# Two-expert layer: all rows to their first expert, then on to the second, with transposed loads

**Trace summary.** One profiled execution on the slowest core, in us unless ns is written; L12 is line 12 of the kernel. 1 busy time (PEld: TensorE's weight loads), 2 busy tenths in 40 slices (PEclk: granted clock), 3 DMA queues, 4 the chain that ended last, 5 costly groups with the idle time before them and its releaser, 6 DMA issues.

```text
span 739.2 us, 19598 instructions
## 1 busy us (share of the span) xinstructions
PE 591.0 (80%) x5149; PEld 393.1 (53%) x5150; DVE 540.2 (73%) x1243; ACT 393.7 (53%) x856; POOL 416.7 (56%) x368
## 2 busy tenths in 40 slices
PE   5768779994656556999986769999998999999940
PEld 3423324441214434776654647777776877768830
DVE  3977887745989988677982637767776888888825
ACT  4611133424966237577882446666666776667720
POOL 4325994002751400777787777777776666775650
PEclk9969889997996558899998969999999999999985
DMA  7911154899800000111112223332232245642329
GB/s 272 304 65 58 58 170 130 161 160 161 261 0 0 2 1 0 45 49 48 49 43 82 83 64 82 82 84 74 81 85 58 72 125 161 175 123 69 84 58 298
DMA packets 95522, 73.52 MB, mean 99 GB/s; under 512 B 9140, under 2 KB 86889, under 8 KB 95490
## 3 DMA queue, kind: packets, MB, share of 16 engines
q1 hardware_dynamic: 86402, 56.21, 29.6%
q0 software_dynamic: 9088, 16.94, 6.8%
HBM read 36.90 MB, written 38.04 MB: 101 GB/s over the span
## 4 chain that ended last, share of the span: by engine, by line
PE 29%; issue 24%; DVE 13%; POOL 12%; DMA 4%; ACT 1%; POOLq 0%; SPq 0%; ACTq 0%; DVEq 0%
PE bank L1227 9%; PE bank L1228 7%; PE bank L1229 7%; POOL rows_by_token L507 5%; POOL rows_by_expert L492 5%; POOL misc L481 2%; DMA misc<-rows_by_token 2%; DVE region L1090 2%; PE bank L1417 2%; DMA region<-rows_by_expert 1%; PE bank L1406 1%; DVE st L924 1%; PE bank L1368 1%; DVE xres L919 1%; PE bank L1325 1%
## 5 line engine op out<-in xcount | busy, mean ns | idle before, releaser
L1227 PE MATMUL bank<-region 128*128 (+3 forms) x1384 | 329.8, 261 | 29.7 <-ACT region L690 14.6
L1228 PE MATMUL bank<-region 128*128 (+3 forms) x1384 | 329.1, 259 | 0.0
L1229 PE MATMUL bank<-region 128*128 (+3 forms) x1384 | 328.4, 259 | 0.0
L507 POOL DMA_INDIRECT rows_by_token<-region,tails x156 | 160.0, 1025 | 74.6 <-issue 37.7
L1227 PEld LDWEIGHTS bank<-region 128*128 128x128 f16 (+1 forms) x1384 | 136.8, 99 | 83.6 <-issue 43.5
L1229 PEld LDWEIGHTS bank<-region 128*128 128x128 f16 (+1 forms) x1384 | 138.1, 100 | 28.8 <-issue 3.6
L1228 PEld LDWEIGHTS bank<-region 128*128 128x128 f16 (+1 forms) x1384 | 137.8, 100 | 28.0 <-issue 4.0
L690 ACT ACTIVATE region<-bank,vec 128x256 f32<-128x256 f32 x312 | 130.9, 475 | 31.3 <-PE bank L1229 23.0
L1161 DVE CAST region<-region 128x512 f16<-128x512 f32 x156 | 81.6, 523 | 64.9 <-ACT region L690 64.2
L1166 DVE TENSOR_TENSOR region<-region 128x512 f16<-128x512 f32 x156 | 108.4, 695 | 10.8 <-issue 0.4
L492 POOL DMA_INDIRECT rows_by_expert<-region,idx x64 | 71.6, 1119 | 61.1 <-DVE tile_e L1067 41.9
(11 more groups left out here) (196 smaller groups left out, 808.5 us busy)
## 6 DMA issues: line engine op xcount, KB each, us to landing
rows_by_expert<-trash SPq DMA_DIRECT2D x78, 130.0 KB, 4.2
region<-rows_by_expert SPq DMA_DIRECT2D x78, 130.0 KB
misc<-rows_by_token SPq DMA_DIRECT2D x32, 256.0 KB, 4.4
weights_cut<-wprep SPq DMA_DIRECT2D x9, 512.0 KB, 3.0
region<-weights_cut SPq DMA_DIRECT2D x1, 4608.0 KB, 18.3
region<-in_adj SPq DMA_DIRECT2D x8, 512.0 KB, 7.8
xres<-in_x SPq DMA_DIRECT2D x8, 512.0 KB, 8.6
result<-xres SPq DMA_DIRECT2D x16, 256.0 KB
```

The source lines that it names most:

```text
L507: pool.indirect_dma_start(ys, bass.IndirectOffsetOnAxis(tails[:, at:at + 1].bitcast(i32), 0), yr[u][:, j * D:(j + 1) * D], None, bounds_ch ...
L1227: mm(o, lh, rh, start=start, stop=False)
L1228: mm(o, lh, rl, start=False, stop=False)
L1229: return mm(o, ll, rh, start=False, stop=stop)
```

**Old kernel.**

- measured, median of 3 (lowest to highest): 742.86 us (742.29 to 743.0)
- the profiled execution: 740.98 us, span 739.2 us
- busy: TensorE, VectorE, ScalarE, GpSimd: 591.0, 540.2, 393.7, 416.7 us
- VectorE, high part of 512 columns (L1161): 156 times, mean 523 ns
- VectorE, low part of 512 columns (L1166): 156 times, mean 695 ns
- GpSimd, scatters of the dispatch (L492): 128
- GpSimd, scatters of results (L507): 156, mean 1025 ns
- bytes moved by DMA: 73.52 MB
- last sum of the shared expert on VectorE (L1096), in the chain of waits: starts at 399.00 us, takes 0.69 us
- last products on TensorE: in the stage from 706 to 712 us; none from 712 us on

**Task.**

```python
x = x + _L0_gnn_ref(_layernorm(x, axis=-1), adj, ...)
x = x + _L0_ffn_ref(_layernorm(x, axis=-1), ...)
# _L0_ffn_ref, F = 512, E = 8, K = 2, gelu exact
shared = gelu(x @ W1s + b1s) @ W2s + b2s
rw = jax.nn.softmax(x @ Wr, axis=-1)
topw, topi = jax.lax.top_k(rw, K)
topw = topw / jnp.sum(topw, axis=-1, keepdims=True)
mask = jnp.sum(jax.nn.one_hot(topi, E, dtype=topw.dtype) * topw[..., None], axis=-2)
h = gelu(jnp.einsum('bsd,edf->bsef', x, W1p) + b1p)
priv = jnp.einsum('bsef,efd->bsed', h, W2p) + b2p
return shared + jnp.einsum('bsed,bse->bsd', priv, mask)
```

**Patch.** All rows now go to their first expert in one pass of 39 tiles, and to their second in another pass of 39. A dispatched row carries its float16 high and low parts, its place in the second pass, its two weights and its token. The first pass writes the row with its weighted result to the place of the second pass; the second adds its own result, and a scatter with addition puts the sum onto the output, where the residual with the shared expert was stored before. Tiles of both passes are loaded by a transposing DMA, straight into the layout that the up products read, in a ring of four. The rows with their tails are loaded by a second, plain DMA. The tile's address comes from a table, by a register load on SyncE. The gelu's result has two buffers, and the up products run two tiles ahead of the down products. The output has spare rows at its end, which take what padded rows add; they are cut off on return. The rows of the second half are made during the first half of the shared tiles, two groups of rows beside each shared tile.

```diff
-TILES = (2 * TOK // HALVES + E * (TR - 1)) // TR
-NR = HALVES * TILES
-STEP = 1
+TILES = (TOK + E * (TR - 1)) // TR
+PHASES = 2
 XGROUPS = ((0, 2), (2, 4), (4, 6), (6, BATCH))
-LATE = 34
-SUM0 = 24
-ROW = D + 2
+NR = PHASES * TILES
+RING4 = 4
+RCAP = TOK + TR
+SPARE = TILES - TOK // TR
+TAIL = 8
+PADS = E + SPARE
+AW = D + TAIL
+BW = AW + D
+AT, W1ST, W2ND, WHO = range(D, D + 4)
...
-        xs = nc.dram_tensor("rows_by_expert", (NR * TR, ROW), f32, kind="Internal").ap()
-        ys = nc.dram_tensor("rows_by_token", (2 * TOK, D), f32, kind="Internal").ap()
+        xs = nc.dram_tensor("first_rows", (E * RCAP + SPARE * TR, AW), f32, kind="Internal").ap()
+        xs2 = nc.dram_tensor("second_rows", (E * RCAP + SPARE * TR, BW), f32, kind="Internal").ap()
...
-            def load_rows(u, g, use):
-                sp.wait_ge(xr_t, use)
-                sp.wait_ge(tails_read, use)
-                sp.dma_start(xr[u].rearrange("p (j n) -> p j n", j=RB),
-                             xs[ds(g * TR, TR), :].rearrange("(j p) n -> p j n", p=P)).then_inc(xr_loaded[u], 16)
...
-            def load_y(u, n):
-                for k in range(2):
-                    sp.dma_start(yload[u][k].rearrange("p (b d) -> p b d", b=GB),
-                                 ys[ds(k * TOK + n * GB * P, GB * P), :].rearrange("(b p) d -> p b d", p=P)).then_inc(y_loaded[u], 16)
...
+            at = sp.alloc_register("row_at")
+            def row_at(table, n):
+                sp.reg_load(at, table[0:1, n:n + 1])
+                return sp.snap(at, min_val=0, max_val=E * RCAP + (SPARE - 1) * TR)
+            def rows_of(table, g, cols):
+                return table[ds(row_at(tile_row, g), TR), cols]
+            def load_first(i):
+                u, turn = i % RING4, i // RING4
+                if turn:
+                    sp.wait_ge(up_done, NSH + FC * (i - RING4 + 1))
+                sp.dma_start_transpose(xt_ring[u].rearrange("p (s n) -> p s n", s=2),
+                                       rows_of(xs, i, slice(0, D)).bitcast(f16)).then_inc(xt_loaded[u], 16)
+                if turn:
+                    sp.wait_ge(passed_on[u], 16 * RB * turn)
+                sp.dma_start(rows_b[u].rearrange("p (j n) -> p j n", j=RB)[:, :, 0:AW],
+                             rows_of(xs, i, slice(0, AW)).rearrange("(j p) n -> p j n", p=P)).then_inc(rows_loaded[u], 16)
+            def load_second(i):
+                u, turn = i % RING4, i // RING4
+                g = TILES + i
+                sp.wait_ge(up_done, NSH + FC * (TILES if i < RING4 else g - RING4 + 1))
+                sp.dma_start_transpose(xt_ring[u].rearrange("p (s n) -> p s n", s=2),
+                                       rows_of(xs2, g, slice(0, D)).bitcast(f16)).then_inc(xt_loaded[u], 16)
+                if turn:
+                    sp.wait_ge(added[u], 16 * RB * turn)
+                sp.dma_start(y_rows[u].rearrange("p (j n) -> p j n", j=RB),
+                             rows_of(xs2, g, slice(D, BW)).rearrange("(j p) n -> p j n", p=P)).then_inc(rows_loaded[u], 16)
...
+            for s in range(HALVES):
+                sp.wait_ge(dispatched[s], 16 * HB)
+            for i in range(RING4):
+                load_first(i)
+            for t in range(NT - 2, NT):
+                store(t)
+            for i in range(RING4, TILES):
+                load_first(i)
+            for u in range(RING4):
+                sp.wait_ge(passed_on[u], 16 * RB * len(range(u, TILES, RING4)))
+            for i in range(TILES):
+                load_second(i)
+            for u in range(RING4):
+                sp.wait_ge(added[u], 16 * RB * len(range(u, TILES, RING4)))
+            sp.wait_ge(stored, 16 * NT)
...
-            def give_back(u, g):
-                wait_alone(pool, y_out, g + 1 + RING, pool_tick)
-                wait_alone(pool, tails_read, g + 1, pool_tick)
...
-                    at = (g * RB + j) * 2
-                    pool.indirect_dma_start(ys, bass.IndirectOffsetOnAxis(tails[:, at:at + 1].bitcast(i32), 0),
-                                            yr[u][:, j * D:(j + 1) * D], None,
-                                            bounds_check=2 * TOK - 1, oob_is_err=False).then_inc(returned[u], 16)
...
+            def pass_on(i):
+                u = i % RING4
+                pool.wait_ge(y_out, i + 1 + RING)
                 for j in range(RB):
+                    row = rows_b[u][:, j * BW:(j + 1) * BW]
+                    pool.indirect_dma_start(xs2, bass.IndirectOffsetOnAxis(row[:, AT:AT + 1].bitcast(i32), 0),
+                                            row, None,
+                                            bounds_check=E * RCAP - 1, oob_is_err=False).then_inc(passed_on[u], 16)
+            def add_up(i):
+                u = i % RING4
+                pool.wait_ge(y_out, TILES + i + 1 + RING)
+                for j in range(RB):
+                    row = y_rows[u][:, j * AW:(j + 1) * AW]
+                    pool.indirect_dma_start(out, bass.IndirectOffsetOnAxis(row[:, WHO - D:WHO - D + 1].bitcast(i32), 0),
+                                            row[:, TAIL:AW], None, compute_op=ALU.add).then_inc(added[u], 16)
+            for s in range(HALVES):
+                pool.wait_ge(pay_l[s], HT)
+                pool.wait_ge(route_ready, s + 1)
+                for n in range(HB):
+                    dispatch(s, n)
+            for i in range(TILES):
+                pass_on(i)
+            pool.wait_ge(stored, 16 * NT)
+            for i in range(TILES):
+                add_up(i)
...
-            def weighted_out(u, g, free):
-                if free is not None:
-                    wait_alone(act, returned[u], free, act_tick)
-                wait_alone(act, down_done, NT + g + 1 + RING, act_tick)
+            def weighted_out(i, r, turn):
+                act.wait_ge(rows_loaded[r], 16 * (turn + 1))
+                wait_alone(act, down_done, NT + i + 1 + RING, act_tick)
+                row = rows_b[r].rearrange("p (j n) -> p j n", j=RB)
                 for j in range(RB):
-                    ins = nc.scalar.activation(yr[u][:, j * D:(j + 1) * D], bank[4 + u][:, j * D:(j + 1) * D], ACT.Copy,
-                                               scale=tails[:, ds(g * RB * 2 + 2 * j + 1, 1)])
+                    ins = nc.scalar.activation(row[:, j, AW:BW], bank[4 + r % 2][:, j * D:(j + 1) * D], ACT.Copy,
+                                               scale=row[:, j, W1ST:W1ST + 1])
                 ins.then_inc(y_out, 1)
+            def act_tile(ph, i, r, out_turn):
+                gelu_routed(ph, i, r % 2, r, 0)
+                if ph == 0 and out_turn is not None:
+                    weighted_out(i - 3, (r + 1) % RING4, out_turn)
+                gelu_routed(ph, i, r % 2, r, 1)
...
-            def combine(u, n, turn, whole):
-                v.wait_ge(y_loaded[u], 32 * turn)
-                acc = xres[:, ds(n * GB * D, GB * D)]
-                if whole:
-                    tt(acc, acc, yload[u][0], ALU.add).then_inc(y_used, 1)
-                v.wait_ge(y_used, n + 1)
-                tt(acc, acc, yload[u][1], ALU.add).then_inc(combined, 1)
...
+            def sum_out(i, r, turn):
+                g = TILES + i
+                v.wait_ge(rows_loaded[r], 16 * (len(range(r, TILES, RING4)) + turn + 1))
+                v.wait_ge(down_done, NT + g + 1 + RING)
+                row = y_rows[r].rearrange("p (j n) -> p j n", j=RB)
+                for j in range(RB):
+                    y = row[:, j, TAIL:AW]
+                    ins = stt(y, bank[4 + r % 2][:, j * D:(j + 1) * D], row[:, j, W2ND - D:W2ND - D + 1], y, ALU.mult, ALU.add)
+                ins.then_inc(y_out, 1)
+            def cut_tile(ph, i, r, out_turn):
+                g = ph * TILES + i
+                u = r % 2
+                cut_high(g, u, 0)
+                cut_low(g, u, 0)
+                if ph == 1 and out_turn is not None:
+                    sum_out(i - 3, (r + 1) % RING4, out_turn)
+                cut_high(g, u, 1)
+                cut_low(g, u, 1)
...
-            def routed_t(u, g, turn):
-                pe.wait_ge(xr_loaded[u], 16 * turn)
-                pe.wait_ge(xr_l, g + 1)
-                for j in range(RB):
-                    ins = transpose(bank[6 + u][:, j * P:(j + 1) * P], xr[u][:, j * ROW:j * ROW + D], ident[:, :])
-                ins.then_inc(xr_t, 1)
...
+            def routed_up(g, r, turn, e):
+                u = r % 2
+                pe.wait_ge(xt_loaded[r], 16 * (turn + 1))
+                x_ = (xt_ring[r][:, 0:TR], xt_ring[r][:, TR:2 * TR])
                 for c in range(FC):
-                    up_part(u, g, e, c)
-            def routed_down(u, g, number):
-                e = experts.of(number)
+                    if c % 2 == 0:
+                        pe.wait_ge(gelu_done, NSH + FC * (g - 1) + c + 2)
+                    l = (wall[:, ds(e * 2048 + W1S + c * P, P)], wall[:, ds(e * 2048 + W1L + c * P, P)])
```

(204 more changed lines are left out.)

445 lines of the change are left out of this document (173 added, 272 removed).

**After the run.** Run time went up by 34.1%.

The change makes the kernel slower: 995.45 us (994.62 to 996.97) against 742.58 us (740.95 to 743.0) for the kernel before in the same rounds, a ratio of 1.3413 with a 95% interval from 1.3387 to 1.3439. The prediction had the direction but stopped at 830 us and at most 900 us. The profiled execution has a span of 995.2 us against 739.2 before.

What follows compares the result with a forecast made beforehand. It took a SyncE wait loop over two tiles as the bound: 399 us, 5 for row splitting, 423 for both passes and 8 at the end, about 835. Predicted 830 us, 8 times in 10 between 757 and 900.

Steps and rivals of the forecast that it cites:

- the direction: Whole kernel: slower than the kernel before by over 0.2%, chance 0.79.
- The prediction's sum: Whole kernel: 399 us, 5 for added row splitting, 423 for both passes, 8 at the end; about 835 us.
- 399 us, its starting point: Start of the routed part, whose 78 tiles ran from about 399 to 712 us in the kernel before.
- the 8 us put for the end: End of the kernel: 8 us added after both passes, with the gap between the passes partly in it.
- this loop: SyncE: transposed load of i+1 waits behind the scatter of i-4, so up(i+1) hangs on up(i-1); 5.15, then 5.7 us a tile.
- 10.3 us a turn: First pass: up products, gelus, weighting, scatters, landing, register load and issue (0.4, guessed), transposed load; 10.3 us for two tiles.
- the two scatters with landing: GpSimd's part of the loop: two scatters issued one after the other 2.3 us, landing another 2.3.
- 11.4 us on a turn: Second pass: two cuts, 1.2 us, and weighting on VectorE join the chain, giving 5.7 us a tile.
- The tail behind the last tile: End of routed part: most of the 27 us for loading, adding and storing the sums goes away.
- the transposes on TensorE: Routed part: two transposes, 0.23 us of each 3.40 us tile, go away with their two cuts.
- 5 us for making the float16 parts ahead of the routing: Ahead of the routed part: the added splitting of rows costs 5 us.
- the other side: Routed part: chain fits in two tile times, below 7 us, TensorE stays the bound, about 670 us; faster had chance 0.20.

**Why the time rose by 253 us, and what the prediction had right and wrong.**

**The main cause.** SyncE issues its DMAs in the order of its program. Between two transposed loads, each of which only needs a free buffer, it waits until the tile four back has been scattered and has landed, because the plain load of the tile's rows reuses that slot. So the next up products hang on a chain through TensorE, ScalarE (in the second pass VectorE), GpSimd, two scatters, SyncE and the transposed load, once for every two tiles: 11.8 us a turn in the first pass, 17.0 in the second, or 5.9 and 8.5 us a tile, where TensorE had done a tile in 3.40. With nothing changed but the plain loads issued two places later, the kernel took 754.2 us in place of 995.5, and its span went from 995.2 to 758.8. With them one place later it took 828.2 us. The wait for the scatter stayed in both programs; what changed is only which load stands behind it.

**How the miss adds up.** The prediction's sum was 835 us; the span is 160 us longer. Of these, 25 lie ahead of the routed part (6.6 of them because 399 us, its starting point, was the last shared sum but one; the last had stood at 405.6), 30 in the first pass and 113 in the second, less the 8 us put for the end, which the second pass contains.

**Direction and mechanism: right.** The prediction named this loop before the kernel ran: the transposed load of tile i+1 stands behind the wait for the scatter of i-4, whose result is written in the turn of tile i-1. The trace of the kernel after shows exactly these steps.

**The first pass: nearly right.** It predicted 10.3 us a turn; the chain shows 11.8. SyncE's two register loads and the plain load's issue between them take 1.3 us, and had been guessed at 0.4. The half of the up products and the two gelus take 2.0 us and not 1.6. From the end of the weighting to GpSimd's start go 0.8 us that had been left out. In the other direction, the two scatters with landing take 3.9 us and not 4.6: the landing is counted from the start of the second scatter, so its time on GpSimd had been counted twice. The pass takes 231 us against 201 in the sum.

**The second pass: here the prediction failed.** It put 11.4 us on a turn (5.7 a tile) by adding the cut and VectorE's weighting to the first pass's loop. It measured 17.0 (8.5 a tile), and the pass took 335 us against 222. This step was wrong in kind. It took for granted that the sum of a tile only follows the cut of the next gelu's result, and missed what that cut itself waits for: the down products two tiles before, which TensorE runs only after all the up products of the newest tile. So 4.9 us of TensorE's work stood in the loop where 0.66 for half the up products and 0.95 for gelus had been put. With the sum moved ahead of the cut on VectorE the kernel took 917.5 us, 78 less, and the second pass 256. The second miss was of size: the scatter with addition was priced like a plain one. In the chain two such scatters with the landing take 5.2 us, where 4.6 had been put and two plain ones of the first pass take 3.9. With the addition left out the kernel took 946.9 us, and the second pass 292, 43 us less.

**The clock.** The prediction had the up products at full speed. While the loop binds, the up products that stand in its turn in the second pass take 0.21 us for each matmul of 256 columns, against 0.11 at full clock; the granted clock over that pass was 0.70. That is the lower of the two levels, 1.2 GHz against 2.4, for much of the time. The Trainium skill (TensorE: Matmul & The Clock Gate, Part 1) says that the gate passes either half or all of the pulses, with nothing in between, and these two durations agree. The lower clock made the loop longer, but it is a consequence: with the rows issued two places later the clock was 0.95 in the second pass with no other change.

**What was thought to be won.** The tail behind the last tile and the transposes on TensorE did go, and it shows once the loop is out: with the plain loads two places later and VectorE's sum ahead of the cut, both passes together take 306.0 us, where the routed part with its final sums took 333.6 before. Of these 28 us the later end of the shared part uses up 23. The prediction also allowed 5 us for making the float16 parts ahead of the routing. The last sum of the shared expert came 23 us later (429.0 against 405.6 us). In the traces it is about 8 us late at the first choice of experts (274.2 us, before 266.1), where VectorE waits up to 3.2 us at a time for GpSimd's low parts to free a buffer. It is 18 us late at the first of the sixteen sums of the shared expert (307.7, before 289.5) and 43 at the seventh (380.9, before 337.4): these tiles carry two groups of rows each and take 11 to 13 us, where before they mostly took 7. The last nine tiles win back 20. No run isolated this part.

**What the prediction said of the other side.** It gave about 670 us if the loop fitted into two tile times. The loop did not fit, and 670 was too low even with it out of the way: with the plain loads two places later and VectorE's sum first the kernel took 738.0 us. The shared part ends later, the first pass takes 3.5 us a tile and not 3.2, and the second meets GpSimd, whose two scatters of 1.56 us and more, with 0.3 us behind each, make 3.8 us a tile.

**What to carry to other kernels.**

When two loads share one issuing engine, do not put the one with the long wait ahead of the one that feeds the bottleneck: issue the urgent load first and let the other lag. Here a lag of one place won 167 us and a lag of two 241. A loop through several engines costs its whole time divided by the tiles that it spans, so count that span from the program order of every engine in it, and ask for each step what its engine must finish first, not only what the step reads. Here the loop showed in the trace as low busy shares on all engines, waits that go round in a circle, and groups of issues with gaps between them.

**What the runs showed that had not been expected.**

- A scatter with addition holds GpSimd for 1.56 us where a plain one takes 0.96 to 1.02, and the second lands 3.3 us after its start against 2.2 to 2.6. In the second pass a transposed load also lands later, 3.2 us (median) against 2.7 with the addition left out. Why, no run shows; in the first pass, with plain scatters of longer rows, it takes 3.1.
- Issuing a transposed load holds SyncE for 1.21 us, a plain one 0.38; it lands 3.1 and 3.2 us after its start (medians of the two passes), a plain one after 2.2. The Trainium skill (DMA: Bandwidth & Descriptors, Latency and other measured facts) gives 261 GB/s as the effective rate of a DMA transpose whose middle dimension is not contiguous; by that, 128 KB would be some 0.5 us, an estimate. The landing times here are far above it and closer to a plain load's. No run varied the size, so how much of them is fixed is not shown.
- In the turns looked at, the clock goes with the pause of TensorE, and so makes a slow loop slower. In the change TensorE stood idle for 7.8 us before the up products at 844.58 us, and they took 0.21 us a matmul. With the plain loads one place later it stood idle for 3.8 us before those at 705.74, and they took 0.11. It is not the number of tiles in a turn that decides this: with VectorE's sum moved ahead a turn also held three tiles, but the pause before the up products at 816.23 us was 7.5 us, and they took 0.21.
